# Weight splits of the second attention moved into the first, low parts of the MLP and the experts dealt out anew

### What does this kernel compute?

```python
x = x + cross_attention(layernorm(x), ctx)       # 16 heads of 32, softmax, Wq Wk Wv Wo
u = layernorm(x)
y = layernorm(u) * ln1_w + ln1_b                 # second attention
q, k = tanh(y @ W_Q) * pi/4, tanh(y @ W_K) * pi/4
V = y @ W_V                                      # 512 -> 16 heads x 64
heads = cumsum over tokens of cos(q - k) * V, divided by that of cos(q - k)
u = u + heads @ W_O                              # 1024 -> 512
u = u + gelu((layernorm(u) * ln2_w + ln2_b) @ W1 + b1) @ W2 + b2    # 512 -> 2048 -> 512
x = x + u
e = argmax(layernorm(x) @ router_w.T + router_b) # one of 32 experts per token
x = x + relu(relu(layernorm(x) @ weights1[e] + bias1[e]) @ weights2[e] + bias2[e])
```

### What was edited?

ScalarE casts `wo`, `wV` and `wO` in steps between its other work of the first attention; GpSimd makes the low parts of all three there too. In the MLP, VectorE makes the low parts of `w2[1..3]` and of expert piece 3, GpSimd those of `w2[0]` and of pieces 0, 1 and 2. From piece 4 on the pieces alternate as before. Slots and places in `split_arena` are dealt out anew, and expert loads are asked for one by one when the slot's last reader is done, in between the loads of `W2`. Helpers and places that only name new addresses are left out below.

```diff
-DVE_PIECES = 0, 2, 4, 6, 8, 10, 12, 14
+DVE_PIECES = 3, 4, 6, 8, 10, 12, 14
...
+        w1_raw = [slot(i, KD, 512) for i in (3, 4, 5, 6)]
+        w2_raw = [slot(i, 4, D) for i in (1, 0, 1, 0)]
+        ex_raw = [slot(2 if j < 2 else (3, 4, 1, 2, 5, 6, 0)[(j - 2) % EX_SLOTS], 4, 512) for j in range(len(PIECES))]
...
             sp.wait_ge(S["y1_lo"], KC)
             load(wV_raw[1], WV[1], "wV_in1")
-            sp.wait_ge(S["wo_lo"], 1)
+            sp.wait_ge(S["wo_lo"], 4)
+            load(wO_raw[0], WO[0], "wO_in0")
+            for i in range(2):
+                sp.wait_ge(S["wV_lo"], 2 * i + 2)
+                load(w1_raw[i], W1[i], f"w1_in{i}")
+            sp.wait_ge(S["s_mm"], 2 * HP)
+            load(w1_raw[2], W1[2], "w1_in2")
+            sp.wait_ge(S["wO_lo"], 6)
             load(w2_raw[0], W2[0], "w2_in0")
-            sp.wait_ge(S["s_mm"], 2 * HP)
-            load(wO_raw[0], WO[0], "wO_in0")
             sp.wait_ge(S["pv_mm"], 2 * HG)
-            load(w1_raw[0], W1[0], "w1_in0")
-            sp.wait_ge(S["wV_lo"], 2)
-            load(w1_raw[1], W1[1], "w1_in1")
-            sp.wait_ge(S["wV_lo"], 3)
-            sp.wait_ge(S["wV_lo_dve"], 2)
-            load(w1_raw[2], W1[2], "w1_in2")
+            load(w2_raw[1], W2[1], "w2_in1")
+            sp.wait_ge(S["wO_lo"], 8)
+            load(w1_raw[3], W1[3], "w1_in3")
             sp.wait_ge(S["qk_mm"], 1)
-            load(w1_raw[3], W1[3], "w1_in3")
-            for i in range(2):
-                sp.wait_ge(S[("wO_lo", "wO_lo_pool")[i]], 4)
-                load(w2_raw[1 + i], W2[1 + i], f"w2_in{1 + i}")
+
+            def piece(j):
+                kind, i = PIECES[j]
+                load(ex_raw[j], (E1, E2)[kind][i], f"ex_in{j}")
+
+            piece(0)
+            sp.wait_ge(S["w2_lo"], 1)
+            load(w2_raw[2], W2[2], "w2_in2")
+            sp.wait_ge(S["hT_mm"], 4)
+            load(at(F, 68.25, D + P)[0:EXPERTS], e2, "e2_in")
+            sp.wait_ge(*low_of_piece(0))
+            piece(1)
             sp.wait_ge(S["w2_lo_dve"], 1)
             load(w2_raw[3], W2[3], "w2_in3")
-            sp.wait_ge(S["hT_mm"], 4)
-            load(at(F, 68.25, D + P)[0:EXPERTS], e2, "e2_in")
-
-            first_use = ("up_mm", 1), ("w2_lo", 1), ("up_mm", 2), ("w2_lo", 2), ("up_mm", 3), ("w2_lo", 3), ("up_mm", 4)
-            for j, (kind, i) in enumerate(PIECES):
-                if j < EX_SLOTS:
-                    sp.wait_ge(S[first_use[j][0]], first_use[j][1])
-                else:
-                    sp.wait_ge(*low_of_piece(j - EX_SLOTS))
-                load(ex_raw[j], (E1, E2)[kind][i], f"ex_in{j % EX_SLOTS}")
+            for i in range(2):
+                sp.wait_ge(S["up_mm"], i + 1)
+                piece(2 + i)
+            sp.wait_ge(S["w2_lo_dve"], 2)
+            piece(4)
+            sp.wait_ge(*low_of_piece(1))
+            piece(5)
+            for i in range(2, MLP_G):
+                sp.wait_ge(S["up_mm"], i + 1)
+                piece(4 + i)
+            sp.wait_ge(S["w2_lo_dve"], 3)
+            piece(8)
+            for j in range(9, len(PIECES)):
+                sp.wait_ge(*low_of_piece(j - EX_SLOTS))
+                piece(j)
...
-            normalise(0)
-            pool.wait_ge(S["wo_in"], 16)
-            round_to(wo[:, 0], wo_raw).then_inc(S["wo_hi"], 1)
-            pool.wait_ge(S["wo_hi"], 1)
-            low_pieces(wo[:, 1], wo_raw, wo[:, 0], "wo_lo")
-            normalise(1)
-            pool.wait_ge(S["kv_mm"], 16)
-            for k in range(KD - 1):
-                pool.wait_ge(S[f"wV_in{k // 2}"], 16)
-                round_to(wV[:, 0, k], wV_raw[k // 2][:, k % 2]).then_inc(S["wV_hi"], 1)
-                pool.wait_ge(S["wV_hi"], k + 1)
-                for h in range(2):
-                    half_row = slice(h * 512, h * 512 + 512)
-                    ins = low(wV[:, 1, k, half_row], wV_raw[k // 2][:, k % 2, half_row], wV[:, 0, k, half_row])
-                ins.then_inc(S["wV_lo"], 1)
+            normalise(0, (0,))
+            first_out_low((0, 1))
+            normalise(0, (1, 2, 3))
+            first_out_low((2, 3))
+            for k in range(KD):
+                value_low(k)
+            normalise(1, (0,))
+            out_low((4, 5), 1)
+            normalise(1, (1, 2, 3))
+            out_low((0, 1, 2, 3), 2)
+            out_low((6, 7), 3)
             power(1, 1)
             power(2)
             pool.wait_ge(S["a_ok"], 4)
-            for c in range(4):
-                pool.wait_ge(S["wO_hi"], 2)
-                low(wO[:, 1, 4 + c], wO_raw[1][:, c], wO[:, 0, 4 + c]).then_inc(S["wO_lo_pool"], 1)
-            pool.wait_ge(S["ln_out"], 6)
-            g.tensor_tensor(xs, xs, b2_bc, ALU.add).then_inc(S["xb2_ok"], 1)
+            pool.wait_ge(S["w2_hi"], 1)
+            low_pieces(w2[0][:, 1], w2_raw[0], w2[0][:, 0], "w2_lo")
+            expert_low(0)
             power(3)
             pool.wait_ge(S["ln_out"], 8)
-            for i in range(1, MLP_G):
-                mlp2_low(i)
+            g.tensor_tensor(xs, xs, b2_bc, ALU.add).then_inc(S["xb2_ok"], 1)
+            for j in range(1, 3):
+                expert_low(j)
             pool.wait_ge(S["z2_ok"], 2)
             pool.wait_ge(S["xb2_ok"], 1)
             g.tensor_tensor(xs, xs, z, ALU.add).then_inc(S["base_ok"], 1)
-            for j in range(len(PIECES)):
-                if j == 4:
-                    power(4)
-                    pool.wait_ge(S["route_ok"], 1)
+            power(4)
+            pool.wait_ge(S["route_ok"], 1)
+            for j in range(3, len(PIECES)):
                 if j not in DVE_PIECES:
                     expert_low(j)
...
             exps(0, range(4))
             values_out(0, 2)
+            act.wait_ge(S["wo_in"], 16)
+            a.copy(wo[:, 0], wo_raw).then_inc(S["wo_hi"], 1)
             exps(0, range(4, HP))
-            for n in (0, 2):
-                keys_out(1, n)
+
+            def value_weights_high(i):
+                act.wait_ge(S[f"wV_in{i}"], 16)
+                a.copy(wV[:, 0, 2 * i:2 * i + 2], wV_raw[i]).then_inc(S["wV_hi"], 1)
+
+            keys_out(1, 0)
+            value_weights_high(0)
+            keys_out(1, 2)
             for n in (0, 2, 4, 6):
                 turned_out(0, n)
+                if n == 0:
+                    value_weights_high(1)
                 if n == 4:
                     for hg in range(2):
                         heads_high(0, hg)
             for hg in (2, 3):
                 heads_high(0, hg)
+            act.wait_ge(S["wO_in1"], 16)
+            a.copy(wO_early[:, 4:6, 0], wO_raw[1][:, 0:2]).then_inc(S["wO_hi"], 1)
             exps(1, range(4))
             values_out(1, 0)
+            act.wait_ge(S["wO_in0"], 16)
+            a.copy(wO_early[:, 0:4, 0], wO_raw[0]).then_inc(S["wO_hi"], 1)
             exps(1, range(4, HP))
             values_out(1, 2)
             for n in (0, 2, 4, 6):
                 turned_out(1, n)
+                if n == 2:
+                    act.wait_ge(S["kv_mm"], 16)
+                    a.copy(wO_late[:, :, 0], wO_raw[1][:, 2:4]).then_inc(S["wO_hi"], 1)
                 if n == 4:
                     for hg in range(2):
                         heads_high(1, hg)
             for hg in (2, 3):
                 heads_high(1, hg)
-
-            act.wait_ge(S["wV_in1"], 16)
-            act.wait_ge(S["kv_mm"], 16)
-            a.copy(wV[:, 0, KD - 1], wV_raw[1][:, 1]).then_inc(S["wV_hi_act"], 1)
-            for i in range(2):
-                act.wait_ge(S[f"wO_in{i}"], 16)
-                act.wait_ge(S["pv_mm"], 2 * HG)
-                a.copy(wO[:, 0, 4 * i:4 * i + 4], wO_raw[i]).then_inc(S["wO_hi"], 1)
...
-            for gq in range(4):
-                act.wait_ge(S["hT_mm"], gq + 1)
-                a.copy(hT[:, 0, 2 * gq:2 * gq + 2], HT[gq][:, 0:2 * P].rearrange("p (c q) -> p c q", c=2)).then_inc(S["hT_hi"], 1)
-            mlp2_high(1, "v2_mm", 2)
-            a.activation(spare[:, 1:2], half_pi, ACT.Gelu_apprx_tanh)
-            affine(1, bank[5], *ln2)
-            mlp2_high(2, "v2_mm", 2)
-            mlp2_high(3, "wo2_mm", 2)
-
             def expert_high(j):
-                act.wait_ge(S[f"ex_in{j % EX_SLOTS}"], 16 * (j // EX_SLOTS + 1))
+                act.wait_ge(S[f"ex_in{j}"], 16)
                 if j < 2:
-                    act.wait_ge(S["wo2_mm"], 2)
+                    act.wait_ge(S["v2_mm"], 2)
                 elif j < 6:
                     act.wait_ge(S["dn_mm"], j - 1 + (j == 5))
                 else:
                     kind, i = PIECES[j - 6]
                     act.wait_ge(S[("eup_mm", "edn_mm")[kind]], i + 1)
                 a.copy(ex[j][:, 0], ex_raw[j]).then_inc(S["ex_hi"], 1)
+
+            a.activation(spare[:, 1:2], half_pi, ACT.Gelu_apprx_tanh)
+            expert_high(0)
+            for gq in range(4):
+                act.wait_ge(S["hT_mm"], gq + 1)
```

(92 more changed lines are left out.)

### What does the profiler show before the change?

How to read it: one execution, slowest core, us unless ns; L and a number is a source line. 1 busy time by engine, 2 the same in 40 slices (tenths; PEclk the granted TensorE clock), 3 DMA queues, 4 the chain that set the end, 5 groups by cost and what they waited for, 6 DMA issues and landing times.

```text
span 186.1 us, 3160 instructions; the slowest of 8 cores (177.1 to 186.2 us)
## 1 busy us (share of the span) xinstructions
PE 169.9 (91%) x1256; PEld 138.3 (74%) x1256; DVE 112.7 (61%) x222; ACT 92.0 (49%) x146; POOL 114.8 (62%) x86
## 2 busy tenths in 40 slices
PE   7399999989998998897997999977899999999993
PEld 7278956867675888775987988965777788877772
DVE  0380774524557454899983324747929679779941
ACT  2420726243476348891277576975065677740000
POOL 0010892199225899004808999999597797999200
PEclk9999999999999999999999999999789999999999
DMA  4999999400515009319784399999998994000001
GB/s 128 256 310 294 299 325 348 178 0 4 185 48 190 35 7 324 127 21 370 289 308 166 104 340 342 310 340 326 340 391 299 373 282 169 0 0 4 0 0 56
DMA packets 7118, 36.68 MB, mean 197 GB/s; under 512 B 800, under 2 KB 1312, under 8 KB 3264
## 3 DMA queue, kind: packets, MB, share of 16 engines
q1 hardware_dynamic: 6672, 35.70, 56.0%
q10 hardware_dynamic: 432, 0.79, 1.4%
HBM read 36.22 MB, written 0.26 MB: 196 GB/s over the span
## 4 chain that ended last, share of the span: by engine, by line
PE 45%; DVE 22%; POOL 13%; DMA 9%; ACT 5%; issue 4%; DVEq 0%; POOLq 0%
PE psum L1065 13%; POOL split_arena L222 9%; DVE split_arena L472 8%; PE psum L794 6%; PE psum L796 5%; PE psum L795 5%; DMA plain_arena<-E 5%; DMA plain_arena<-ctxT 3%; DVE split_arena L760 2%; PE psum L861 2%; PE psum L873 2%; PE psum L822 2%; PE psum L827 2%; PE psum L828 2%; POOL split_arena L219 2%
## 5 line engine op out<-in xcount | busy, mean ns | idle before, releaser
L222 POOL TENSOR_TENSOR split_arena<-plain_arena,split_arena 128x512 fp32r<-128x512 f32 (+1 forms) x49 | 89.5, 1859 | 18.3 <-DVE plain_arena L637 11.5
L472 DVE TENSOR_TENSOR split_arena<-plain_arena,split_arena 128x512 fp32r<-128x512 f32 (+2 forms) x31 | 43.1, 1414 | 25.1 <-ACT split_arena L440 11.0
L794 PE MATMUL psum<-split_arena 128*128 128x512 f32 (+1 forms) x120 | 45.7, 381 | 2.7 <-DVE split_arena L472 1.2
L795 PE MATMUL psum<-split_arena 128*128 128x512 f32 (+1 forms) x120 | 43.4, 362 | 0.0
L796 PE MATMUL psum<-split_arena 128*128 128x512 f32 (+1 forms) x120 | 43.4, 362 | 0.0
L432 ACT CAST split_arena<-plain_arena 128x2048 fp32r<-128x2048 f32 x16 | 30.6, 1910 | 12.1 <-PE psum L1065 5.3
L794 PEld LDWEIGHTS psum<-split_arena 128*128 128x128 f32 x120 | 22.6, 188 | 11.5 <-issue 3.2
L796 PEld LDWEIGHTS psum<-split_arena 128*128 128x128 f32 x120 | 22.6, 189 | 3.7
L795 PEld LDWEIGHTS psum<-split_arena 128*128 128x128 f32 x120 | 22.7, 189 | 2.9
L1065 PE MATMUL psum<-split_arena 128*128 128x512 f32 x96 | 24.8, 414 | 0.0
L1065 PEld LDWEIGHTS psum<-split_arena 128*128 128x128 f32 x96 | 18.7, 198 | 4.7 <-issue 0.8
(11 more groups left out here) (118 smaller groups left out, 192.4 us busy)
## 6 DMA issues: line engine op xcount, KB each, us to landing
plain_arena<-E SPq DMA_DIRECT2D x16, 1024.0 KB, 9.1
plain_arena<-W SPq DMA_DIRECT2D x8, 1024.0 KB, 5.9
plain_arena<-WO SPq DMA_DIRECT2D x2, 1024.0 KB, 11.3
plain_arena<-WV SPq DMA_DIRECT2D x2, 1024.0 KB, 10.0
plain_arena<-ctxT SPq DMA_DIRECT2D x6, 256.0 KB, 9.9
plain_arena<-Wq SPq DMA_DIRECT2D x1, 1024.0 KB, 11.1
plain_arena<-Wo SPq DMA_DIRECT2D x1, 1024.0 KB, 15.2
plain_arena<-Wk ACTq DMA_DIRECT2D x3, 256.0 KB, 7.3
```

The lines of the kernel that those rows point to most:

```text
L222: return g.tensor_tensor(dst, src, hi.bitcast(F32), ALU.subtract)
L472: return d.tensor_tensor(dst, src, hi.bitcast(F32), ALU.subtract)
L794: mm(dst, w[1], m[0], start=first, stop=False)
L795: mm(dst, w[0], m[1], start=False, stop=False)
```

### What were the times without the change?

| what | before |
|---|---|
| median of 3 runs | 188.46 us (187.98 to 188.96) |
| the profiled execution, its own time | 188.19 us |
| its span on the slowest core (core 3) | 186.2 us (all cores 177.1 to 186.2) |
| TensorE busy | 169.7 us (91%) |
| VectorE busy | 112.3 us (60%) |
| ScalarE busy | 92.1 us (49%) |
| GpSimd busy | 114.7 us (62%) |
| moved by DMA | 36.68 MB, mean 197 GB/s |
| granted TensorE clock, core 3 | 0.991 |

### What did the forecast say?

The path before the experts was taken to run through TensorE and its short waits for a normalisation or split weight. Terms: 0.7 + 0.7 + 0.8 + 2.0 - 0.4 = 3.8 us, 188.46 to about 184.7, range 182.3 to 187.3.

### Did it help?

Change in run time: -3.0%.

The kernel after takes 182.50 us in the median of six runs (180.29 us the shortest), the kernel before 188.22 us in the median of six runs. The ratio is 0.970, with a 95% interval of 0.9645 to 0.9755, so the gain is about 5.6 us (4.6 to 6.7). The forecast gain was 3.8 us.

A forecast was written before the change was run, and what follows sets the result against it.

The forecast's parts named there:

- GpSimd's power behind the value weights' low parts: Second layer norm: GpSimd's power queued behind the value weights' low part; making those low parts earlier saves about 0.7 us.
- Six VectorE low parts in the second attention: Ahead of masks and division, VectorE no longer makes six 0.6 us low parts between 79.5 and 83.8; saves 0.7 us.
- the low part of the first MLP piece: VectorE's 3.27 us low part held the residual sum until 94.14, TensorE finishing by about 94.0; saves 0.8 us.
- The cast ahead of the last gelu: MLP: ScalarE waited 1.17 us for an expert load and cast it first, TensorE stood still 2.22 us; saves 2.0 us.
- The stop that the prediction feared: A ScalarE cast ahead of exps or a gelu meets an unlanded load; two or three 2 us stops give about 190.
- The other MLP time is TensorE's own.: MLP: apart from the wait at the last gelu, the time was taken as TensorE's own, with no further gain counted.
- Casts in the first attention: ScalarE gets casts of 5 MB, 9.6 us, between exps and copies; they fit idle times nearly everywhere, cost 0.4 us.
- The gain passes through the expert stage whole.: After routing the twelve-piece split is unchanged and GpSimd's six-piece stream only starts earlier, so the gain is passed on whole.

### Why was the prediction right, and where a step of it missed?

The direction and the range were right; the gain of 5.6 us was forecast as 3.8. The main cause of the gain is that waits of TensorE went from three places. The weights of the second attention, split early, give 2.0 us on every core by the trace. An expert cast that stood ahead of the last gelu and waited for its load gives 1.9 us by timed runs of that one move. VectorE's subtraction of the mean ahead of the router, no longer run beside a GpSimd low part, gives 1.25 us by the trace of core 3. They add up to 5.2 of 5.6 us, but they come from different cores and runs: only the second is isolated by timed runs, and the third wasn't there on two cores of the kernel before. Core 3 alone, the slowest in both profiles, went from 186.2 to 180.7 us: 2.0 in the second attention, 1.05 up to the MLP's residual, 1.26 from there to the logits and 1.33 in the expert stage, less 0.1 before.

- **GpSimd's power behind the value weights' low parts, 0.7 us.** Right: the stage to the turn behind that norm went from 15.18 to 14.45 us, on all cores.
- **Six VectorE low parts in the second attention, 0.7 us, and the low part of the first MLP piece, 0.8 us.** Together 1.5 forecast and 1.28 measured (23.61 to 22.33 us). The second was right: against the end of TensorE's product ahead of it the residual sum came 0.77 us earlier. The other six were worth 0.5. VectorE's time there was not all given back: in the kernel after it waits 1.01 us for ScalarE and 0.83 us for TensorE's value product between its masks. One of the six stood at 76.5 us, ahead of the stretch that was read.
- **The cast ahead of the last gelu, 2.0 us.** Right in kind and size. With that one cast moved behind the gelu and nothing else, the kernel before took 0.9899 of its time, 1.9 us less (1.2 to 2.6). With a cast put ahead of the last gelu of the kernel after, one that has to wait for a product, TensorE stood still 4.46 us on every core and 4.8 us of the gain were lost, 3.9 of them by the gap itself and the rest with the fall of the clock at it. The worth differs by core: in the profile of the kernel before, TensorE's wait was 0 on two cores, 1.0 to 2.2 us on four and 3.3 and 4.3 us on two. I read core 3's 2.22 us as if it stood for the kernel; the metric takes the slowest of eight. On core 3 itself the residual came only 1.05 us earlier in this stage. The wait shrank by 1.46 us; the other 0.4 us went earlier, as TensorE began its first product with `W2` 8.56 us behind the layer norm's first turn instead of 8.36, and its second 15.05 instead of 14.70. The stop that the prediction feared, a cast ahead of a gelu that meets a load not yet landed, did come on cores 0, 1 and 2 of the kernel after, where TensorE waited 1.2, 1.3 and 1.8 us. They had begun this stage early and were not the slowest.
- **"The other MLP time is TensorE's own."** This is the step that missed. Between the residual add and the logits TensorE waited for VectorE's two-part subtraction, which on core 3 took 1.85 us before and 0.60 after; on cores 1 and 7 of the kernel before, where the residual came late, it took 0.6 already. It was slow because GpSimd was making low parts: with such low parts held back into that place, the kernel after took 1.96 us for it and its logits came 1.4 us later behind the residual. The time of that kernel was 0.9722 of before against 0.970, 0.4 us, and the intervals overlap. The extra 1.25 us is as long as one GpSimd low part of 128x512 (1.27 us). The Trainium skill, "SBUF — State Buffer", section "Who interferes with whom", says that a VectorE operation such as `tensor_scalar` in a two-port mode and a GpSimd operation block each other for a whole instruction; by that the subtraction would be late by one low part, and the trace agrees. The row of the subtraction was there to be read in the kernel before.
- **Casts in the first attention, a cost of 0.4 us.** Nothing is seen of it: core 3 reached the second softmax at 58.59 us before and 58.71 after, and the next stage got shorter by just the power's wait. Each cast fitted into a wait of ScalarE.
- **The gain passes through the expert stage whole.** It did not, core by core. On core 3 it grew there by 1.33 us, since in the kernel before TensorE's granted clock was down for the first expert product (twelve matmuls in 4.58 us, the next twelve in 3.00). On cores 2 and 4 it shrank by 1.5 us, from 52.5 to 54.0 us. The falls at this place follow from TensorE's small waits around the router's turns: with these waits filled by warming matmuls, none of five cores with a slow subtraction fell there, where 14 of 18 had. The Trainium skill, "TensorE: Matmul & The Clock Gate", section "What's actually happening", says that the granted clock depends on how busy TensorE has been recently; by that, warming matmuls would keep it, and the trace of these waits agrees. The run with the waits filled took as long as the kernel before (1.0015, 0.9963 to 1.0067), so the falls didn't set the end on its slowest cores, and I don't count them. But its MLP waits of 3.2 and 3.4 us stayed, so it doesn't show what the falls cost once those waits are gone.

What stays open is how the gain of the slowest core divides among the waits, the falls of the clock and the length of the expert stage. With low parts put back beside the subtraction in the kernel after, the clock fell again on most cores, and both together cost 0.4 us by the ratios. An estimate from the two intervals reaches from a gain of 1.2 us to a cost of 2.0, which holds the 1.25 us but not that and a fall's 1.3 us together. Held away from the low parts in the kernel before, the subtraction brought 0.6 to 4.0 us, which holds 1.25 but doesn't measure it, as the expert stage became about 1.4 us shorter than the kernel after's in the same run.

### What carries over to other kernels?

In a kernel on many cores that is measured by its slowest, read a wait for a load on all cores before pricing it; here one wait was between 0 and 4.3 us. Keep casts of weights that come by DMA behind the work that TensorE needs next, and look at what GpSimd does beside each short VectorE operation of the path, since a split of work by free time alone can put a long low part there. A priced stage should be added up to its end by every engine's rows, and not called TensorE's own because TensorE is 90% busy in it.

### What did the runs show of the hardware?

- After a gap of 4.46 us TensorE's clock fell on all eight cores, at the gap. Where the granted clock fell at the start of the experts, TensorE's waits around the router's turns were each under 0.9 us (0.35, 0.84 and 0.61 us on core 3), with turns and warming matmuls between them. In three runs it fell on 14 of the 18 cores with these three waits. With 1.4 us of warming matmuls inside them (0.83 and 0.61 us) it fell there on none of eight.
- The expert stage, with no fall of the clock, took 52.5 us on some cores and kernels and 54.0 us on others. In the long form VectorE's last two low parts take 4.1 and 3.4 us, in the short one 2.7 to 2.9 and 2.5 to 2.7. In the long form GpSimd's stream of low parts begins 2.7 us behind the first logit matmul, in the short one 3.7 us or more, while VectorE's second low part starts at 7.0 us in both. All cores of the kernel after are in the long form, so 1.4 us may still lie there; it wasn't tried.
